# VectorE's normalisation in six steps between the blocks of the next group, in the both-ways layer of a graph network kernel

### Which function is being tuned?

```python
edge_index = jnp.stack([src, dst])
...
h = jnp.maximum(_layernorm(x, axis=-1), 0.0)
x = x + _L1_gnn_ref(h, edge_index, L1_gnn_W_self, L1_gnn_b_self, L1_gnn_W_neig, L1_gnn_b_neig)
h = jnp.maximum(_layernorm(x, axis=-1), 0.0)
...
def _L1_gnn_ref(curr_fea, edge_index, W_self, b_self, W_neig, b_neig):
    num_nodes = curr_fea.shape[0]
    src, dst = (edge_index[0], edge_index[1])
    src_all = jnp.concatenate([src, dst], axis=0)
    dst_all = jnp.concatenate([dst, src], axis=0)
    nei_sum = jax.ops.segment_sum(curr_fea[src_all], dst_all, num_segments=num_nodes)
    out = curr_fea @ W_self.T + b_self + (nei_sum @ W_neig.T + b_neig)
    return out
```

### Which lines change?

`add` becomes a generator of six steps, `add_steps`. In the both-ways layer, for groups 0 to 3, `add` only stores the generator; the next `mix` runs one step after each of its blocks from the second on, and what is left after the last block. The fifth step holds nothing. For groups 4 to 6, and in every other layer, all steps run at once, as before.

```diff
--- before.py
+++ after.py
@@ -1390,6 +1390,8 @@
             def _(dve):
                 per_step = (9 if norm else 0) + (2 if root is not None else 0)
 
+                left_over = [iter(())]
+
                 def mix(g):
 
                     n, _ = size(g)
@@ -1404,6 +1406,10 @@
                             turned_counts = mix_bank[done % 2][:, (t - a) * 4 * P:(t - a) * 4 * P + n * P]
                             one = dve.tensor_tensor(to, to, turned_counts.rearrange("p (c n) -> p c n", n=P), ALU.add)
                         one.then_inc(mixed, 1)
+                        if at:
+                            next(left_over[0], None)
+                    for _ in left_over[0]:
+                        pass
 
                 def begin(i, seq, b, g):
 
@@ -1421,6 +1427,14 @@
                         for ahead in ((0, 1) if g == 0 else (g + 1,) if g < GROUPS - 1 else ()):
                             mix(ahead)
                 def add(seq, b, g, r):
+                    steps = add_steps(seq, b, g, r)
+                    if both_ways and g + 2 < GROUPS - 1:
+                        left_over[0] = steps
+                    else:
+                        for _ in steps:
+                            pass
+
+                def add_steps(seq, b, g, r):
                     _, k = size(g)
                     dve.wait_ge(w_done, seq + 1)
                     if r:
@@ -1435,6 +1449,7 @@
                             ALU.mult, ALU.add).then_inc(acc_done, 1)
                     if r != rels - 1:
                         return
+                    yield
                     dve.wait_ge(acc_done, added(seq + 1))
                     mine = hbuf[b // rels]
                     if root is not None:
```

### What did one profiled run look like?

How to read it: one execution, slowest core, us unless ns; L and a number is a source line. 1 busy time by engine, 2 the same in 40 slices (tenths; PEclk the granted TensorE clock), 3 DMA queues, 4 the chain that set the end, 5 groups by cost and what they waited for, 6 DMA issues and landing times. The chain is left out here.

```text
span 3121.0 us, 48595 instructions
## 1 busy us (share of the span) xinstructions
PE 1653.9 (53%) x14526; PEld 1129.9 (36%) x14526; DVE 2021.5 (65%) x9316; ACT 846.4 (27%) x1810; POOL 1034.8 (33%) x1090
## 2 busy tenths in 40 slices
PE   1599999997999989999777870000000000000000
PEld 1499999993555545555554440000000000000000
DVE  7799999983443401112452232688888898888885
ACT  1377777760000000101011010222232222222331
POOL 6300000000000051000000056777777777777741
PEclk8799999998999999999898895555555555555555
DMA  4145545458888689885854563222222222222210
GB/s 110 57 190 230 211 196 235 200 212 308 275 280 268 197 271 314 272 275 173 326 204 178 187 217 87 54 55 55 55 54 54 55 54 55 54 55 55 52 35 14
DMA packets 227636, 485.92 MB, mean 156 GB/s; under 512 B 25664, under 2 KB 180414, under 8 KB 221062
## 3 DMA queue, kind: packets, MB, share of 16 engines
q1 hardware_dynamic: 188918, 411.27, 37.0%
q0 software_dynamic: 34624, 70.83, 9.9%
q10 hardware_dynamic: 3920, 2.03, 0.2%
HBM read 356.13 MB, written 127.95 MB: 155 GB/s over the span
## 5 line engine op out<-in xcount | busy, mean ns | idle before, releaser
L1325 PE MATMUL bank<-l_slot,parts 128*128 128x512 f16 (+2 forms) x4550 | 906.8, 358 | 42.3 <-DMA l_slot<-adj 24.3
L1677 POOL DMA_INDIRECT g_ring<-table,g_source x764 | 726.0, 950 | 261.9 <-issue 234.7
L1325 PEld LDWEIGHTS bank<-l_slot,parts 128*128 128x128 f16 x4550 | 407.6, 99 | 479.7 <-DMA l_slot<-adj 25.7
L821 ACT ACTIVATE b_batch<-bank 128x1000 f16<-128x1000 f32 (+1 forms) x400 | 393.2, 988 | 171.1 <-PE bank L860 165.7
L874 PE MATMUL bank<-b_batch,parts 128*128 128x128 f16 (+1 forms) x6250 | 401.4, 218 | 2.0 <-issue 2.0
L874 PEld LDWEIGHTS bank<-b_batch,parts 128*128 128x128 f16 x6250 | 372.1, 98 | 14.4 <-issue 2.1
L1739 ACT ACTIVATE parts<-g_ring,g_c 128x128 f32<-128x128 f32 x764 | 227.3, 386 | 411.2 <-DVE g_c L1897 411.2
L1431 DVE SCALAR_TENSOR_TENSOR l_acc<-bank,rcnt,l_acc 128x128 f32<-128x128 f32 x200 | 56.9, 344 | 425.4 <-PE bank L1336 425.4
L1487 POOL CAST place_i<-place 128x25 int32<-128x25 f32 x1 | 0.2, 205 | 979.1 <-POOLq L84 979.1
L1365 ACT ACTIVATE l_sums<-bank,unscales 128x512 f32<-128x512 f32 (+2 forms) x91 | 57.8, 635 | 935.0 <-PE bank L1325 935.0
L1913 DVE SCALAR_TENSOR_TENSOR bank<-bank,g_ab,parts 128x128 f32<-128x128 f32 x876 | 242.6, 351 | 55.0 <-ACT parts L1739 51.2
(11 more groups left out here) (298 smaller groups left out, 2112.7 us busy)
## 6 DMA issues: line engine op xcount, KB each, us to landing
l_slot<-adj SPq DMA_DIRECT2D x60, 1664.0 KB, 7.3
adj<-b_batch SPq DMA_DIRECT2D x49, 2000.0 KB, 9.7
l_slot<-adj SPq DMA_DIRECT2D x60, 1536.0 KB, 6.9
l_slot<-sum_adj SPq DMA_DIRECT2D x18, 1664.0 KB, 9.1
l_slot<-sum_adj SPq DMA_DIRECT2D x18, 1536.0 KB, 9.5
sum_adj<-b_total SPq DMA_DIRECT2D x25, 800.0 KB, 12.5
g_ring<-table,g_source POOLq DMA_INDIRECT x764, 2.6
l_column<-sum_adj SPq DMA_DIRECT2D x6, 1664.0 KB, 13.6
```

The costliest lines, as they stand in the source:

```text
L821: act.activation(batch[:, e, 0:n, :, at:at + 4], counts.rearrange("p n (h c) -> p h c n", h=n), ACT.Copy).then_inc(evicted, 1)
L1325: one = pe.matmul(bank, now[:, a, part, :], slot[hb % slots][:, 0:n, (a - a0) * WIDE:(a - a0 + 1) * WIDE], start=(k == 0 and a == 0 and pa ...
L1677: pool.indirect_dma_start(l.ring[:, k, t, :], None, table, bass.IndirectOffsetOnAxis(l.source[:, k, t:t + 1], 0)) \
```

### How long did it take before?

| What | Value |
|---|---|
| Time, median of 3 | 3120.44 us |
| The profiled execution | 3123.16 us, its span 3121.0 us |
| Mean granted TensorE clock | 0.769 |
| PE busy | 1653.9 us, 53% of the span |
| DVE busy | 2021.5 us, 65% |
| ACT busy | 846.4 us, 27% |
| VectorE's mixing (L1405), in this layer alone | 60.1 us busy in 175 instructions |

### Did it help?

The edit saved 0.8% of the run time.

The changed kernel takes 3095.56 us (median of 6, 3093.64 to 3096.61) against 3120.57 us of the kernel before in the same series: 25.0 us less, a ratio of 0.992 with a 95% interval from 0.9909 to 0.9931, that is 21.5 to 28.4 us less. The forecast was 3098 us, 22 us less.

What follows compares the result with a forecast made beforehand. TensorE was taken to set the both-ways layer's pace, stalled by VectorE's normalisation. 25 us back for four groups, less 2.4 us of stalls and 1 us for transfers, left 22 us: 3098 us, range 3093 to 3106.

Steps and rivals of the forecast that it cites:

- TensorE sets the pace, and VectorE has room for the work in its gaps of 0.56 us: Both-ways layer: VectorE mixes a block in 0.75 us, idles 0.56; 12 gaps make 6.7 us against some 4.9 of steps.
- 6.2 us back for each deferred group, 25 us for four: Groups 0 to 3, both-ways layer: 24.05 - 16.94 - 0.9 (weight products at the group's boundary) = 6.2 us saved each.
- what goes off again: Deductions from the 25 us saved in the both-ways layer: 2.4 us for stalls and 1 us for transfers.
- The statistics step leaves stalls of 0.6 us per group, 2.4 us: Deferred groups: a 1.5 us step starts with VectorE about 0.8 us late; some 0.6 us of stall each, 2.4 in all.
- what the banks forgive: Two banks of turned blocks in the both-ways layer: about 1.1 us of VectorE lateness is absorbed before TensorE stalls.
- 1 us for transfers near their limit: Both-ways layer: transfers already run at 400 GB/s in a group without a stall and would again near that limit; 1 us off.
- The slow side: short halts keep the clock halved, 3132 us: Four deferred groups: clock halved for 26 blocks at 1.3 us more, 34 us lost against 22 saved; slower: 0.02.
- TensorE runs slowly after each stop: Both-ways layer, a few blocks after each stop: granted clock 0.93 in the stretch with a normalisation, 1.00 in that without.

### Why was the prediction right?

Main cause. In the both-ways layer TensorE turns blocks into two banks that VectorE must empty, and it had to stop whenever VectorE did a group's normalisation in one go of 7 us. Cut into steps of at most 1.5 us between the blocks, the same VectorE work hardly stops it. Over the four deferred groups the layer got 24.25 us shorter by the two traces, against the 25.0 us that the times differ by: TensorE's idle time there fell from 19.0 to 1.5 us. With the deferral kept but the work in one piece the kernel took 3121.36 us, as much as the kernel before in its series (3118.58 us) or a little more; that shows the cut, not the delay, as the cause. Below, an interval is the time from one of ScalarE's copies of a group's sums to the next, one per group.

Point by point:

- *TensorE sets the pace, and VectorE has room for the work in its gaps of 0.56 us.* Right. The steps run between the blocks with hardly a gap left, and the first interval fell from 24.05 to 17.86 us.
- *6.2 us back for each deferred group, 25 us for four, ahead of what goes off again.* About right, but as a net figure: with all that went off again, the groups gave 6.2, 5.7, 6.7 and 5.7 us. The forecast had measured a stalled group (24.05 us) against one without a normalisation (16.94 us), and that one held a delay of its own of 0.55 us, where VectorE waited 2.28 us for a transfer. No such delay shows in the deferred groups, so what could be won was nearer 6.7 us a group, 27 us in all, and this term was some 2 us too small. With only two groups deferred, the kernel gained 11.7 us, about half; each group gives its own share.
- *The statistics step leaves stalls of 0.6 us per group, 2.4 us.* The size was right, the place only in part. TensorE's blocks started 0.6, 0.6, 0.6 and 0.9 us late in the four groups, 2.6 us in all. In each of the first three, half of it came right behind the one-tile block, after the statistics, and half behind VectorE's split of the result, to which the forecast gave no cost; in the fourth all of it came behind the split. That the sum fits is partly luck. The idea behind it held, that a piece costs its length less what the banks forgive: with the first four steps in one piece of 3.93 us, TensorE stopped for 1.96 us, and the kernel took 3101.38 us, 17.2 us less than the kernel before in its series.
- *1 us for transfers near their limit.* Didn't arise. The transfers ran at 399 GB/s in the first deferred interval, and VectorE did wait 1.73 us for a slot there, but TensorE's blocks kept their pace of 1.31 us through it.
- The mis-sized terms are thus the gain per group, some 2 us too small over the four, and the transfers' 1 us, which didn't arise. Together they are about the difference between the forecast's 22 us and the measured 25.0 us, whose own interval is 21.5 to 28.4 us.
- *The slow side: short halts keep the clock halved, 3132 us.* It didn't happen. The granted clock is 1.00 in all four intervals, and was so too with the first four steps in one piece, with a halt of 1.8 to 2.0 us in each. The Trainium skill, "TensorE: Matmul & The Clock Gate", section "A second HAM failure mode: psum-queue depth-cycling", tells of a kernel in which short idle times between groups of matmuls, as banks are cycled, make the clock swing between its two levels; in the four deferred groups no swing shows, with halts of up to 0.7 us in the changed kernel and up to 1.96 us with the piece of 3.93 us.
- *TensorE runs slowly after each stop.* Right, and it is a good part of the gain: of the 24.25 us, 17.5 us are idle time and 6.8 us are matmuls that no longer run at the low clock. With the stalls of the kernel before filled by 20 extra matmuls each, and nothing else changed, the four intervals shrank by 7.2 us and the kernel by 5.3 us (3 to 9 us).

### What carries over to other kernels?

When a helper engine empties the few buffers that a saturated one fills, look at the helper's longest uninterrupted piece of other work, not at its busy share: what the piece takes beyond the buffers' lead is a stall, even if the helper is idle 0.56 us of every 1.31 us, as here. With two banks, pieces of 3.93 and 6.92 us each stopped TensorE for 2.0 us less than they took, and steps of at most 1.5 us left delays of 0.3 us. Cut the piece so that each part fits in one gap plus that lead. The parts whose input comes from a third engine stood one or two blocks after the request here; what that placing alone is worth was not tried. The Trainium skill, "Perfetto Trace Analysis", section "Optimization Strategy", says that an equal gap that repeats on the engine that should be full can mean too few buffers or too little room for the next tile. The trace here shows such gaps, 4.4 to 5.2 us once per group, and they went away without another buffer.

Count the price of a stall on TensorE with the slow matmuls behind it: here 19 us of stalls in four groups carried another 7 us.

### What did the runs show of the hardware?

- After TensorE had idled 4.4 to 5.2 us in the four groups, the granted clock was low for some microseconds: 0.63, 0.65, 0.50 and 0.58 on average over the 4.1 us behind the four stalls of the kernel before. Behind the first, four matmuls of 512 columns took 1.91 us instead of 1.03 us, and from 4.1 us on the clock was 1.00 again. With the work in one piece it was 0.50 over the 4.1 us behind the first stall, the lower of the two levels, 1.2 GHz, throughout. The Trainium skill, "TensorE: Matmul & The Clock Gate", section "What's actually happening", gives the same two levels, 1.2 and 2.4 GHz, set by how busy the engine has lately been; the rows agree.
- After halts of 1.8 to 2.0 us, four times in 76 us, the clock stayed at 1.00 in the kernel with the first four steps in one piece. I had expected up to 6 us of loss from it. The length of a halt alone doesn't settle it, though. At the start of the same layer the clock of the changed kernel was at 1.00 while TensorE ran for 1.05 us between a halt of 0.43 us and one of 2.19 us, and behind the second it was 0.50 (columns: stretch, its length, busy time of PE, PEld, DVE, ACT, POOL, granted clock, DMA share, GB/s):

```profile
1508.00:1509.50 1.50, 1.05 (x16) 0.91 (x16) 0.33 (x1) 0.00 (x0) 0.00 (x0) 1.00 1.01 410
...
1511.39 4.86 PE L1302 MATMUL bank<-ident_h,l_column 128*128 128x128 f16 x40 [2.19 <-DVE l_slot L1407]
...
1511.40:1515.50 4.10, 4.02 (x35) 3.44 (x36) 3.16 (x9) 0.00 (x0) 0.00 (x0) 0.50 1.08 405
```

  The kernel before shows the same there: 1.00 while TensorE ran for 1.05 us, then a halt of 2.10 us, and 0.50 over the next 2.7 us. The halts that left the clock at 1.00 each followed 17 to 20 us of nearly unbroken matmuls. Which of these differences decides was not tried.
- Matmuls of no use kept the clock up: with 4.48 us of them in each of the four stalls, and halts of at most 0.83 us behind them, it was 1.00 over the 4.1 us behind each stall. That made the kernel before 0.2% faster, though VectorE still held it up in the same places.
- With the deferred work in one piece the four intervals were 2.6 us longer than before (97.48 against 94.87 us), though the stalls were of like length (19.65 against 18.97 us of idle time). TensorE's busy time in them is 77.75 us against 75.93 us, at a clock of 0.88 against 0.91, so most of that is again the clock; what made it stay low longer there was not tried.
